# A hybrid attention kernel in which twelve steps of the block loop change places

**Profiler page.** How to read it: one execution, slowest core, us unless ns; L and a number is a source line. 1 busy time by engine, 2 the same in 40 slices (tenths; PEclk the granted TensorE clock), 3 DMA queues, 4 the chain that set the end, 5 groups by cost and what they waited for, 6 DMA issues and landing times.

```text
span 684.6 us, 19871 instructions
## 1 busy us (share of the span) xinstructions
PE 613.2 (90%) x6885; PEld 473.1 (69%) x6885; DVE 531.1 (78%) x1368; ACT 467.0 (68%) x843; POOL 92.1 (13%) x144
## 2 busy tenths in 40 slices
PE   2568899899999999999987799999999999999995
PEld 1245677777777777778766676777777777777774
DVE  6583688588888888898766857988888888888875
ACT  1445677577777777777865268777777777777773
POOL 5000121022211122210112210000000000000000
PEclk9998899799999999999999589999999999999998
DMA  4455555445555556555520031122222222222210
GB/s 106 95 108 109 94 113 111 91 89 99 110 111 106 109 101 107 108 108 106 100 47 2 1 96 47 54 57 58 56 61 56 58 52 56 64 56 57 55 26 23
DMA packets 48652, 52.40 MB, mean 77 GB/s; under 512 B 33961, under 2 KB 44011, under 8 KB 47084
## 3 DMA queue, kind: packets, MB, share of 16 engines
q1 hardware_dynamic: 48620, 51.98, 36.1%
HBM read 39.24 MB, written 12.71 MB: 76 GB/s over the span
## 4 chain that ended last, share of the span: by engine, by line
PE 62%; DVE 22%; issue 7%; ACT 4%; DMA 2%; SPq 1%; POOL 1%; DVEq 0%; ACTq 0%
PE ps L775 13%; PE ps L777 13%; PE ps L776 13%; PE ps L730 4%; DVE neg_max L1173 3%; PE ps L624 2%; PE ps L740 2%; PE ps L769 2%; PE ps L685 2%; DVE gn_stats L1122 2%; DVE ln_stats L1202 2%; PE ps L647 2%; PE ps L607 2%; PE ps L634 2%; DVE h L1258 1%
## 5 line engine op out<-in xcount | busy, mean ns | idle before, releaser
L1476 DVE TENSOR_TENSOR hidden_part<-hidden,hidden_part 128x512 fp32r<-128x512 f32 x192 | 139.6, 746 | 53.3 <-ACT hidden_part L1094 41.1
L1093 ACT ACTIVATE hidden<-ps 128x512 f32<-128x512 f32 x192 | 115.1, 599 | 62.6 <-PE ps L777 62.5
L1094 ACT ACTIVATE hidden_part<-ps 128x512 fp32r<-128x512 f32 x192 | 114.0, 594 | 0.0
L775 PE MATMUL ps<-in_part,up_part 97*128 97x512 f32 x192 | 78.6, 409 | 0.0
L775 PE MATMUL ps<-hidden_part,down_part 128*96 128x512 f32 x192 | 76.8, 400 | 1.6 <-DVE hidden_part L1476 1.6
L776 PE MATMUL ps<-in_part,up_part 97*128 97x512 f32 x192 | 76.6, 399 | 0.0
L777 PE MATMUL ps<-in_part,up_part 97*128 97x512 f32 x192 | 76.2, 397 | 0.0
L777 PE MATMUL ps<-hidden_part,down_part 128*96 128x512 f32 x192 | 75.9, 395 | 0.0
L776 PE MATMUL ps<-hidden_part,down_part 128*96 128x512 f32 x192 | 75.4, 392 | 0.0
L1173 DVE TENSOR_REDUCE neg_max<-ps 128x12 f32<-128x768 f32 x64 | 61.0, 953 | 18.0 <-PE ps L647 16.4
L975 ACT ACTIVATE probs<-ps 128x768 f32<-128x768 f32 x64 | 51.4, 804 | 27.8 <-PE ps L668 27.8
(11 more groups left out here) (162 smaller groups left out, 1176.4 us busy)
## 6 DMA issues: line engine op xcount, KB each, us to landing
mix_rows<-mix_dram SPq DMA_DIRECT2D x16, 768.0 KB, 5.0
parts_dram<-parts_room SPq DMA_DIRECT2D x32, 288.0 KB, 2.5
q_packed<-parts_dram SPq DMA_DIRECT2D x96, 96.0 KB
k_split<-parts_dram SPq DMA_DIRECT2D x192, 48.0 KB
x_in<-in_x SPq DMA_DIRECT2D x64, 48.0 KB, 4.3
x_res<-in_x SPq DMA_DIRECT2D x64, 48.0 KB, 4.2
out<-out_sb SPq DMA_DIRECT2D x64, 48.0 KB, 1.9
t_all<-in_L_ffn_w SPq DMA_DIRECT2D x2, 576.0 KB
```

The source lines that it names most:

```text
L775: pe.matmul(out, w_parts[0], x_parts[0], start=start, stop=False)
L1093: act.activation(hidden[n % 4][:, :], up_ps[n % 4], ACT.Gelu).then_inc(hidden_ready, 1)
L1094: act.activation(hidden_parts[n % 4][0][:, :], up_ps[n % 4], ACT.Gelu).then_inc(hidden_part1, 1)
L1476: dve.tensor_tensor(hidden_parts[n % 4][1][:, :], hidden[n % 4][:, :], hidden_parts[n % 4][0][:, :].bitcast(F32), ALU.subtract).then_inc(h ...
```

**Starting point.**

| what | us |
|---|---|
| median of 3 runs | 692.28 (682.58 to 693.95) |
| profiled execution | 686.33, its span 684.6 |
| TensorE (PE) busy | 613.2 (90%) |
| VectorE (DVE) busy | 531.1 (78%) |
| ScalarE (ACT) busy | 467.0 (68%) |
| GpSimd (POOL) busy | 92.1 (13%) |
| one block, start to start of the same step (199.61 to 219.85) | 20.24 |

**Computes.**

```python
x = x + window_attention(group_norm(x))   # 8x8 windows, 12 heads of 8, softmax, projection
t = tokens(x)
t = t + linear_attention(layer_norm(t))   # A = (feature(k)^T feature(v)) * gauss * (1 - lambda), out = q A, projection
t = t + experts(layer_norm(t))            # 4 experts of 384, gelu, the best 2 by a softmax gate
```

**Modification.** Steps change places in the lists of TensorE (first part of the diff), ScalarE (second) and VectorE (third). No step is added, dropped or altered; each keeps its waits. `when(stage, step, ...)` runs the step if its stage is active in this iteration.

```diff
--- before.py
+++ after.py
@@ -803,29 +803,29 @@
                 when(project, v_proj, *j, 1)
                 when(attend, max_transpose, k, u, 0)
                 when(tail_a, oT1, *a, 0)
+                when(attend, scores_of, k, u, 2)
                 when(norm, x_transpose, *n)
                 when(tail_b, attn_sum, *b)
-                when(attend, scores_of, k, u, 2)
                 when(attend, shifted_scores, k, u, 0)
+                when(tail_b, attn_times_proj, *b)
                 when(tail_a, oT1, *a, 1)
-                when(tail_b, attn_times_proj, *b)
+                when(attend, max_transpose, k, u, 1)
+                when(tail_b, fold, *b)
+                when(attend, scores_of, k, u, 3)
                 when(norm, gmean, *n)
-                when(attend, max_transpose, k, u, 1)
-                when(attend, scores_of, k, u, 3)
-                when(tail_b, fold, *b)
+                when(attend, shifted_scores, k, u, 1)
+                when(tail_b, y1, *b)
                 when(norm, gvar, *n)
-                when(attend, shifted_scores, k, u, 1)
                 when(tail_a, oT2, *a)
-                when(tail_b, y1, *b)
+                when(attend, pv, k, u, 0)
                 when(attend, max_transpose, k, u, 2)
                 when(tail_a, y0, *a)
-                when(attend, pv, k, u, 0)
                 when(attend, pv, k, u, 1)
                 when(attend, shifted_scores, k, u, 2)
                 when(norm, q_proj, *n)
                 when(attend, pv, k, u, 2)
+                when(tail_b, h2_transpose, *b)
                 when(attend, max_transpose, k, u, 3)
-                when(tail_b, h2_transpose, *b)
                 when(norm, k_proj, *n)
                 when(tail_a, h1_transpose, *a)
                 when(tail_b, gate, *b)
@@ -1035,18 +1035,18 @@
                         step(*args)
 
                 when(project, second_part, *j, 0)
+                when(tail_a, exp_probs, *a, 3)
                 when(project, second_part, *j, 1)
-                when(tail_a, exp_probs, *a, 3)
                 when(tail_b, exp_kv, *b, 0)
                 when(project, copy_v, *j, 0)
                 when(tail_b, exp_kv, *b, 1)
                 when(project, copy_v, *j, 1)
                 when(attend, pack_max, k, u, 0)
-                when(norm, copy_xT, *n)
                 when(tail_a, copy_o, *a, 1)
                 when(drained, exp_gate, 0)
                 when(drained, input_part, 0, 0)
                 when(drained, input_part, 1, 1)
+                when(norm, copy_xT, *n)
                 when(attend, exp_probs, k, u, 0)
                 when(tail_b, copy_aproj, *b)
                 when(attend, pack_max, k, u, 1)
@@ -1056,8 +1056,8 @@
                 when(attend, copy_o, k, u, 0)
                 when(attend, exp_probs, k, u, 2)
                 when(norm, first_part, *n, 0)
+                when(tail_b, copy_h2T, *b)
                 when(attend, pack_max, k, u, 3)
-                when(tail_b, copy_h2T, *b)
                 when(norm, first_part, *n, 1)
                 when(tail_a, copy_h1T, *a)
 
@@ -1334,29 +1334,29 @@
                 when(project, third_part, *j, 0)
                 when(attend, maxima, k, u, 0)
                 when(project, third_part, *j, 1)
+                when(attend, max_parts, k, u, 0)
                 when(tail_b, features, *b, 0)
-                when(attend, max_parts, k, u, 0)
                 when(attend, maxima, k, u, 1)
                 when(tail_b, features, *b, 1)
+                when(attend, max_parts, k, u, 1)
                 when(drained, gate_shift, 0)
                 when(tail_a, normalise, *a, 0)
-                when(attend, max_parts, k, u, 1)
+                when(attend, maxima, k, u, 2)
                 when(tail_b, mask_attn, *b)
                 when(drained, gate_softmax, 0)
                 when(norm, gn_stats_of, *n)
-                when(attend, maxima, k, u, 2)
-                when(norm, gn_spread_of, *n)
+                when(tail_a, normalise, *a, 1)
                 when(attend, max_parts, k, u, 2)
-                when(tail_a, normalise, *a, 1)
-                when(norm, gn_var_of, *n)
                 when(tail_b, copy_fold, *b)
                 when(drained, gate_compare, 0)
+                when(norm, gn_spread_of, *n)
                 when(attend, maxima, k, u, 3)
+                when(norm, gn_var_of, *n)
+                when(tail_b, residual2, *b)
                 when(norm, gn_apply, *n)
-                when(tail_b, residual2, *b)
                 when(tail_a, residual1, *a)
+                when(tail_b, norm2, *b)
                 when(attend, max_parts, k, u, 3)
-                when(tail_b, norm2, *b)
                 when(norm, rest_of, *n, 0)
                 when(tail_a, norm1, *a)
                 when(drained, gate_rank, 0)
```

**Outcome.** The kernel now needs 1.1% more time.

The changed kernel takes 699.77 us in the median of 26 runs, the kernel before 693.51 us in as many runs; the ratio is 1.0112 with a 95% interval of 1.0058 to 1.0165. It is slower by 1.1%, some 7.8 us. The ratio and its interval compare only each kernel's fast runs, those within 1.5% of its fastest, so the 1.1% stands beside medians of all runs that lie 0.9% apart; the changed kernel's longest run took 1907.36 us.

A forecast was written before the change was run, and what follows sets the result against it. TensorE, busy 259.31 of 280 us in the loop, and VectorE, 229.03, leave only waits to change; about 0.1 us gained per block, 16 times, is 2 us, giving 690 us, range 680 to 702.

The forecast's parts named there:

- a block keeps its length within a few tenths, because waits are only exchanged: Block loop: VectorE's order stays nearly gapless, TensorE's waits are exchanged; about 0.1 us gained per block, 16 times, 2 us.
- the steps can be carried on with their own durations: Within one block: with unchanged step lengths, first residual starts where it did, second norm ends about 0.3 us earlier.
- the change acts only in the block loop: Block loop, about half of the span: only there does the change act; second half of the kernel and DMAs stay.
- the strongest way to a slower kernel is the delayed mask reaching the k projection whole, 0.9 us a block: Block loop: mask delay passes through projection, transposes and q projection, 15 us, giving 707 us; slower by over 2%: 0.14.
- the second residual on VectorE hid it, as forecast: Group norm in the block: apply step about 1.8 us later, behind the second residual, which hides GpSimd's 0.69 us power.

**Why the prediction was wrong.**

The forecast was 690 us, a gain of about 2 us; measured was a loss of 1.1%, with medians of 699.77 us beside 693.51. The main cause is a collision of two engines. GpSimd copies h2T, the transposed output of the second layer norm, and the changed order starts that copy 0.68 us after norm1, VectorE's four instructions that apply the first layer norm, instead of 0.97 us. One of the four then takes 643 ns instead of 316, norm1 grows from 1.03 to 1.36 us, TensorE's transposes of its output (h1) wait for it, and each of 12 blocks grows by 0.40 us, 0.33 of it here. With the copy held back behind norm1 and nothing else altered, the block fell from 20.69 to 20.37 us (20.29 before); with only the three moves that shift the second norm, its transposes and their copy put into the kernel before, norm1 took 1.35 us and the block rose to 20.58 us. The whole kernel's times of these two, 696.41 and 699.34 us, have intervals too wide to decide; the block lengths do.

The range of 680 to 702 us holds 699.77 all the same. That is luck: it had no term for either loss described below.

- **That a block keeps its length within a few tenths, because waits are only exchanged: right for the waits.** The forecast said that the x transposes would start about 0.3 us and the mask of the linear attention about 0.67 us later, that TensorE would then wait for the mask, and that the last rest, a VectorE step behind the k projection, would move by 0.1 us at most. Measured were 0.22 and 0.57 us, a wait of 0.28 us, and 0.18 us: 0.07 at the k projection and 0.11 behind it. (It counted twelve moved steps where the diff has 19; no number of it uses the count.)
- **That the steps can be carried on with their own durations: the step that failed.** The forecast moved intervals about and kept each one's length. It even had the second norm 0.3 us earlier. It did not follow what that starts: with 0.3 us of other VectorE work now between the second norm and norm1, the chain from the second norm over its transposes and ScalarE's copy to GpSimd's copy catches up with norm1 on VectorE. GpSimd is busy 13% of the span, with 1% of the chain that ended last; it lengthened a step that others wait for, from 1.03 to 1.36 us.
- **That the change acts only in the block loop: wrong for the iteration in which the last blocks drain.** It runs the same lists without an attending block, with matmuls at half speed. There the changed order puts y1, the output of the linear attention (1.8 us), ahead of the transposes and the projection that the first residual needs, and VectorE does the second norm behind that residual. From the attention sums to the transposes of the second norm's output it took 13.24 us instead of 11.56; with the order before put back there alone, 11.91 us.
- **That the strongest way to a slower kernel is the delayed mask reaching the k projection whole, 0.9 us a block: not what happened.** The k projection moved by 0.07 us. The group norm's power step on GpSimd came 1.2 us later in the block, and the second residual on VectorE hid it, as forecast. With the copy held back and the drained order put back, and every other move left in, the kernel took 691.81 us, ratio 0.9995 (0.9949 to 1.0041).

The sum now: 12 blocks of 0.33 us are 4.0 us, 12 of 0.07 are 0.8, the drained iteration 1.7: 6.5 us, beside 7.8 us measured (4.0 to 11.4). The two profiled executions differ by more, 11.0 us. Of the other 4.5 us, 1.3 lie ahead of the attention sums in the drained iteration and some 3.1 in the first blocks: the fourth norm1 starts at 149.55 instead of 145.67 us, and 0.8 of that are two blocks' 0.40. In both places matmuls ran at half speed in other stretches of the two executions. That this makes up the 4.5 us is argued from the matmuls' durations and not shown. In the four kernels that have the changed order in the loop, the fourth norm1 started anywhere from 141.97 to 149.55 us, so one pair of executions can't tell whether the order has a share in it, or whether it brings the fall of the clock in the drained iteration forward. That stays open.

**What to carry to other kernels.**

When steps change places, follow each move to the engines that it releases, the idle ones too, and ask which step of a shared resource then runs beside which: a copy on GpSimd that costs nothing where it stands can cost a third of a VectorE step where it lands. In a profile look at the longest instruction of a row of equal ones, not at the median: here three at 320 ns and one at 643 were the collision. And a list that serves the loop also serves the iterations that fill and drain it; an order that is free in the loop has to be read there again.

**What the runs showed of the hardware.**

- A GpSimd copy of 97x512 f32 started 0.03 us ahead of the last of VectorE's four tensor-scalar instructions of 128x96 f32, all in SBUF; that instruction took 643 ns instead of 316 and ended 0.06 us after the copy. It did so in each of 12 blocks (641 to 653 ns), and in no block once the copy stood behind norm1. Where the copy started under the last running instruction (207.54, norm1 ending at 207.60) neither took longer (316 and 611 ns).
- In the drained iteration the same copy took 1.15 us instead of 0.61 in all six kernels profiled. A VectorE tensor-tensor step of 128x896 bf16 had started 0.40 us before it; whether that was the reason was not tried.
- In the drained iteration the same attention sums took 1.59 us instead of 0.84, at the 1.2 of TensorE's two clock levels instead of 2.4 GHz; the granted clock was 0.50 from 382 to 397 us in the kernel before and in the changed one, and 1.00 from 160 to 345 us. In the kernel before, TensorE was busy 9.92 of the 13 us ahead of the fall (360 to 373 us), beside 259.31 of 280 us in the loop. The fall came behind both kv of that iteration in the kernel before, in the first of them in the changed kernel and in both kernels with the drained order put back, and one iteration earlier in the other two.
